# The shared expert's products behind the slot table, and unread products in TensorE's idle stretches

**Trace summary.** The page is one execution under the profiler, slowest core; times in us unless marked ns, Lnnn a source line. Parts: engine busy times, 40 slices in busy tenths (PEclk is TensorE's granted clock), DMA queues, the critical chain, the costliest instruction groups (busy, mean ns, idle before and its releaser), DMA issues.

```text
span 331.7 us, 5473 instructions
## 1 busy us (share of the span) xinstructions
PE 275.9 (83%) x1811; PEld 196.3 (59%) x1811; DVE 161.5 (49%) x414; ACT 147.5 (44%) x362; POOL 131.8 (40%) x123
## 2 busy tenths in 40 slices
PE   2858889999999999999999999869279999996000
PEld 2644667776778676887668788635236666663000
DVE  4293543436654185734452544285724545544233
ACT  3352764656567575676663444570023333331000
POOL 0660851987008940068920000000276554400773
PEclk9997999999999999999999999978959999999555
DMA  7930005100150000600007997110034444422253
GB/s 246 400 119 0 2 0 177 80 0 2 48 207 1 3 0 3 236 2 1 1 2 268 409 365 248 42 63 1 12 102 134 153 152 142 153 82 97 79 142 95
DMA packets 17594, 35.41 MB, mean 107 GB/s; under 512 B 2848, under 2 KB 10272, under 8 KB 17568
## 3 DMA queue, kind: packets, MB, share of 16 engines
q1 hardware_dynamic: 15264, 28.77, 24.2%
q0 software_dynamic: 2304, 6.29, 6.7%
HBM read 29.81 MB, written 5.24 MB: 106 GB/s over the span
## 4 chain that ended last, share of the span: by engine, by line
PE 71%; POOL 5%; issue 3%; DVE 2%; DMA 2%; ACT 2%; POOLq 0%; DVEq 0%
PE bank L596 10%; PE bank L533 9%; PE bank L512 8%; PE bank L461 5%; PE bank L503 5%; PE bank L483 4%; PE bank L614 4%; POOL ctT L1165 4%; PE bank L504 4%; PE bank L587 3%; PE bank L409 3%; PE bank L411 3%; PE bank L410 3%; PE bank L520 2%; PE bank L431 2%
## 5 line engine op out<-in xcount | busy, mean ns | idle before, releaser
L1160 POOL DMA_INDIRECT rope<-xn_rows,idx x32 | 30.4, 951 | 89.6 <-DVE idx L1067 70.2
L899 DVE TENSOR_REDUCE nmax<-bank 128x1 f32<-128x512 f32 x64 | 41.1, 683 | 30.6 <-PE bank L504 30.5
L318 POOL TENSOR_TENSOR rtmp<-abuf,rope 128x512 f32<-128x512 f32 x21 | 27.4, 1305 | 70.7 <-issue 53.4
L753 ACT ACTIVATE prob<-bank,nmax 128x512 f32<-128x512 f32 x48 | 32.7, 684 | 35.5 <-DVE nmax L899 35.4
L596 PE MATMUL bank<-wall,nmat 128*64 (+1 forms) x256 | 32.9, 401 | 0.0
L533 PE MATMUL bank<-pT,kvr 128*64 128x256 f32 x256 | 31.2, 385 | 0.0
L911 DVE COPY pT<-bank 128x512 f32<-128x512 f32 x32 | 21.8, 681 | 19.2 <-PE bank L512 18.9
L503 PE MATMUL bank<-kdup,qsp 128*128 128x512 f32 x64 | 28.5, 445 | 1.4 <-ACT prob L753 1.4
L321 POOL TENSOR_TENSOR roped<-rtmp 128x512 f32<-128x512 f32 x21 | 27.2, 1295 | 1.6
L461 PE MATMUL bank<-roped,gmat 128*128 128x512 f32 x48 | 24.4, 637 | 3.6 <-DVE msplit L871 2.7
L319 POOL TENSOR_TENSOR rtmp<-abuf,rope 128x512 f32<-128x512 f32 x21 | 27.3, 1302 | 0.0
(11 more groups left out here) (181 smaller groups left out, 497.9 us busy)
## 6 DMA issues: line engine op xcount, KB each, us to landing
wall<-in_w_exp SPq DMA_DIRECT2D x32, 384.0 KB, 7.0
y_rows<-nmat SPq DMA_DIRECT2D x32, 128.0 KB, 1.8
wring<-in_w_attn SPq DMA_DIRECT2D x16, 224.0 KB, 4.1
wring<-in_w_attn SPq DMA_DIRECT2D x4, 640.0 KB, 8.2
wring<-in_w_attn SPq DMA_DIRECT2D x4, 512.0 KB, 7.0
rope<-in_rope_q SPq DMA_DIRECT2D x1, 768.0 KB, 6.8
x_sb<-in_x SPq DMA_DIRECT2D x1, 512.0 KB, 3.7
xn_rows<-xn SPq DMA_DIRECT2D x4, 128.0 KB, 1.7
```

Of the source, the lines that this page charges most:

```text
L318: eng.tensor_tensor(t0.rearrange("p (b s) -> p b s", b=B), own.rearrange("p (b s) -> p b s", b=B), cos, ALU.mult)
L753: act.activation(probs[t % 4], s_ps[t % 3][:, :], ACT.Exp, bias=nmax[:, t:t + 1], accum_out=psum_e[:, t:t + 1]).then_inc(s_exp, 1)
L899: dve.tensor_reduce(nmax[:, t:t + 1], s_ps[t % 3][:, :], AX.X, ALU.max, negate=True).then_inc(s_max, 1)
L1160: pool.indirect_dma_start(xg[:, u % XG, :], None, xn_dram, bass.IndirectOffsetOnAxis(idx[:, 1, u:u + 1], 0)) \
```

**Old kernel.**

| | before |
|---|---|
| median of 3 runs | 332.89 us (332.48 to 334.05) |
| the profiled execution's own time | 333.78 us |
| its span | 331.7 us |
| TensorE (PE) busy | 275.9 us, 83% of the span |
| VectorE (DVE) busy | 161.5 us, 49% |
| ScalarE (ACT) busy | 147.5 us, 44% |
| GpSimd (POOL) busy | 131.8 us, 40% |
| TensorE's mean granted clock | 0.934 of full speed |

**Reference program.**

```python
x = x + _L0_xattn_ref(_layernorm(x), ctx_512, Wq, w_kc_q, w_kc_kv, W_qr, W_kr, Wo)
x = x + _L0_ffn_ref(_layernorm(x), gate_weight, e_score_correction_bias, w1, w3, w2, ws1, ws3, ws2)

# _L0_ffn_ref, x flattened to (512, 256)
topk_idx, topk_w = _noaux_tc_gate(x, gate_weight, bias)   # sigmoid, 2 of 4 groups, 4 experts, scaled by 2.5
combine = jnp.zeros((T, E), x.dtype).at[jnp.arange(T)[:, None], topk_idx].add(topk_w)
routed = sum(combine[:, e, None] * _swiglu(x, w1[e], w3[e], w2[e]) for e in range(32))
shared = _swiglu(x, ws1, ws3, ws2)      # silu(x @ ws1.T) * (x @ ws3.T) @ ws2.T
return routed + shared
```

**Patch.** Three things change in TensorE's program, and one in VectorE's.

- The shared expert's hidden products (`shared_hidden`) stand behind the products of the slot table rather than ahead of the counts. Its output products (`shared_out`) stand between the first transposes of gathered rows.
- `keep_busy(n)` issues n products of 512 columns in float32r whose result nobody reads: 6 while the rows are normalized, 14 before the counts, 9 where the shared output products were.
- The hidden products of the first two units come ahead of the transposes of the next two.
- VectorE multiplies the shared expert's gate behind the tables and the top weights.

```diff
--- before.py
+++ after.py
@@ -571,6 +571,11 @@
                                           rows[:, tt, dc * P:(dc + 1) * P], ident[:, :])
                 mm.then_inc(signal, 1)
 
+            def keep_busy(n):
+
+                for _ in range(n):
+                    pe.matmul(bank[0][:, :], kdup[:, 0, 0:P], kdup[:, 0, 0:L], start=True, stop=True)
+
             def logits_T(k):
 
                 for dc in range(ND):
@@ -620,6 +625,12 @@
                     mm = pe.matmul(sh_ps[w][:, :], w_shared[:, a:a + I], xT_f[:, dc, :], start=(dc == 0), stop=(dc == ND - 1))
                 mm.then_inc(signal, 1)
 
+            def shared_out(k):
+                for tt in range(2 * k, 2 * k + 2):
+                    mm = pe.matmul(sy_ps[k][:, (tt % 2) * D:(tt % 2 + 1) * D], sh_g[:, tt * P:(tt + 1) * P],
+                                   w_shared[:, 2 * ND * I:2 * ND * I + D], start=True, stop=True)
+                mm.then_inc(sh_mm, 1)
+
             for k in range(TT // 2):
                 pe.wait_ge(x1_done, k + 1)
                 rows_T(k, r_ps, x_sb, y_mm)
@@ -629,14 +640,11 @@
                 logits_T(k)
             pe.wait_ge(lgT_ev, 1)
             pe.transpose(g_ps, lgT, ident[:, :]).then_inc(lg_mm, 1)
+            keep_busy(6)
             for k in range(TT // 2):
                 pe.wait_ge(x2_n, 2 * k + 2)
                 rows_T(k, n_ps, xn, n_mm)
-            pe.wait_ge(n_ev, TT // 2)
-            pe.wait_ge(d_sh, 16)
-            shared_hidden(0, sh1_mm)
-            shared_hidden(1, sh3_mm)
-            pe.wait_ge(d_moe, 16)
+            keep_busy(14)
             pe.wait_ge(em_done, 1)
             for tt in range(TT):
                 mm = pe.matmul(cnt_ps, emask[:, tt, :], ones_e, start=(tt == 0), stop=(tt == TT - 1))
@@ -653,13 +661,7 @@
             pe.matmul(incl_ps, tri_i, over[0:E, 2, :], start=True, stop=True).then_inc(base_mm, 1)
             pe.wait_ge(cmp_done, 1)
             pe.matmul(eo_ps, ones_e[0:E, :], found[0:E, :], start=True, stop=True).then_inc(eo_mm, 1)
-            pe.wait_ge(sh_gated, 1)
-            for tt in range(TT):
-                mm = pe.matmul(sy_ps[tt // 2][:, (tt % 2) * D:(tt % 2 + 1) * D], sh_g[:, tt * P:(tt + 1) * P],
-                               w_shared[:, 2 * ND * I:2 * ND * I + D], start=True, stop=True)
-                if tt % 2 == 1:
-                    mm.then_inc(sh_mm, 1)
-
+            keep_busy(9)
             pe.wait_ge(eo_done, 1)
             over_w = []
             for u in range(0, NU, 8):
@@ -678,15 +680,27 @@
                     if k == NK - 1:
                         mm.then_inc(inv_mm, 1)
 
+            pe.wait_ge(n_ev, TT // 2)
+            pe.wait_ge(d_sh, 16)
+            shared_hidden(0, sh1_mm)
+            shared_hidden(1, sh3_mm)
             pe.wait_ge(d_ws, 16 * E)
             for j in range(NU // 2 + 2):
+                if j == 1:
+                    hidden(0)
+                    hidden(1)
                 if j < NU // 2:
                     x_rows(2 * j)
+                    if j == 0:
+                        pe.wait_ge(sh_gated, 1)
+                        shared_out(0)
                     x_rows(2 * j + 1)
+                    if j == 0:
+                        shared_out(1)
                 if j >= 2:
                     g_rows(2 * j - 4)
                     g_rows(2 * j - 3)
-                if 1 <= j <= NU // 2:
+                if 2 <= j <= NU // 2:
                     hidden(2 * j - 2)
                     hidden(2 * j - 1)
                 if j >= 2:
@@ -1087,12 +1101,12 @@
             dve.wait_ge(d_gate, 48)
             dve.wait_ge(d_moe, 16)
             route()
+            slots()
+            tables()
+            top_weights()
             dve.wait_ge(sh3_mm, 1)
             dve.wait_ge(sh_silu, 1)
             dve.tensor_tensor(sh_g, sh_ps[1][:, :], sh_s, ALU.mult).then_inc(sh_gated, 1)
-            slots()
-            tables()
-            top_weights()
             places()
             for tt in range(TT):
                 if tt % 2 == 0:
```

**Forecast.** Latency of a chain through VectorE's routing, TensorE's small products, gathers and first unit pairs bounds the start, TensorE the pair loop onward; 2.7 + 1.7 + 0.5 = 4.9 us won takes 332.9 to 328.0 us, range 326.6 to 330.3.

**Effect.** Faster: a run takes 1.1% less time than it did.

The changed kernel takes 329.29 us, median of 10 runs (327.29 to 330.14), against 332.75 us (330.96 to 334.19, 10 runs) for the kernel before. The ratio is 0.9886, 95% interval 0.9857 to 0.9916: 3.8 us faster by the ratio, 3.5 us by the medians. The forecast was 328.0 us, range 326.6 to 330.3, so the measured time lies inside it, 1.3 us above its middle.

What follows compares the result with a forecast made beforehand.

Steps and rivals of the forecast that it cites:

- The counts start 2.7 us earlier: Before the counts: with the shared expert's eight half-clock passes moved away, counting starts near 224.8 us, 2.7 us won.
- All of it reaches the first gather: From counts to pair loop: what is won before the loop should reach the end, so the full 2.7 us counts.
- likelier miss: Ahead of the counts: the 14 fillers run at half clock, costing 1 to 2 us of the gain; 329.5 us.
- The first pair at full clock: After the 4.56 us gather wait: first hidden pair 1.95 us, not 3.68, 1.7 won; transposes around it perhaps 0.5.
- The pair moved up: Between the gathers: the hidden pair goes before the next transposes, so little of the 2 us shared output products shows.

**Why the prediction was right, and where it was too high.**

**The main cause is TensorE's clock.** The change won 3.8 us (ratio 0.9886; medians 332.75 and 329.29 us) because TensorE no longer runs at 1.2 GHz in two places that set the end: in the shared expert's eight passes, which held up the counts (6.31 us), and in the first pair's hidden products (3.68 us, now 1.95). In the traces, counted from the last attention products, 4.21 us are won: 1.78 ahead of the first gather of rows and 2.43 behind it. The fillers, unread products that keep TensorE busy, and the moves each give a part alone: six fillers with nothing moved took 330.98 us (ratio 0.9929, 2.4 us faster), the moves with no filler 332.02 us (ratio 0.9962, 1.3 us faster). The sum, 3.7 us, is the whole within the intervals.

**The counts start 2.7 us earlier: right, though the moving did not need to do it.** The prediction said that counting waited for eight passes of the shared expert at half clock and would start 2.7 us earlier without them. It started 2.68 us earlier. But with six fillers alone and the eight passes left in place they took 3.70 us rather than 6.31, ended before VectorE had the expert mask that the counts need, and the counts started 2.59 us earlier. Moved without fillers, the counts also started 2.69 us earlier, and all of it was lost again behind them, nearly all at half clock: from the counts to the slot products 8.93 us passed in place of 7.24, the 64 slot products took 3.56 us in place of 2.06, and the first gather came 0.51 us later than before the change.

**All of it reaches the first gather: the step that failed.** The sum carried 2.7 us through to the gathers and so took the stretch from counts to row table at full clock, as it was before. It got 1.78 us; 0.90 are missing.

The larger part is the clock's: it fell to half near 225 us, in the counting products, and came back near 232, so the slot products took 2.68 us in place of 2.06, 0.62 us more. The kernel before had no such fall there; its clock had just come back during the shared passes.

The other 0.27 us are not the clock's: the product behind VectorE's `found` comparison starts 2.72 us behind the counts where it was 2.45, and it does so too in an execution whose clock read 1.00 up to that product. VectorE starts this comparison 0.45 to 0.46 us behind the end of the product that it waits for in all five traces with the moved order, and 0.18 to 0.19 us behind in the three without; what causes it stays open.

The size of the clock's part depends on the execution. With the first pair put back, and with 19 fillers in place of 14, the dip was over before the slot products, and only 0.27 us of the start won was lost up to the first gather. What lies ahead of the counts does not prevent the fall: with 19 fillers and only 0.27 us of idle time left, the clock fell all the same. In the trace the nine fillers in the dip are worth their place: without them the slot products took 3.63 us and the first gather came 1.01 us later. The kernel took 330.46 us (ratio 0.9910), which by itself is not clear of the whole change's 0.9886.

The prediction's likelier miss, 329.5 us, is near the measured 329.29, but that is luck: it had the 14 fillers run at half clock and delay the counts, and they ran at full clock, 3.43 us, and ended 1.41 us before the counts could start.

**The first pair at full clock: right, 2.43 us against 2.2 forecast.** The prediction said that the shared passes fit into the 4.56 us in which TensorE waited for gathered rows, would take about 3.2 us there, and would leave the clock up, so that the first pair's hidden products cost 1.95 us in place of 3.68. The passes took 3.70 us, since not all of the 6.31 that were halved had run at half clock (the clock of the kernel before came back in the window at 226 us, before they ended); it cost nothing, as 0.95 us of the wait was left. The pair took 1.95, and the time from the first gather to the first collect fell from 69.21 to 66.78 us. This part comes from the move: it stayed without any filler (66.83 us). Six fillers and 17 more in the same wait, with nothing moved, gave 68.00 us (331.00 us, ratio 0.9942), since the clock fell again between the gathered rows. There the moved kernel has the shared output products to do; that these are what holds its clock is likely, but no run moved them alone.

**The pair moved up: credited with keeping the cost of the output products hidden, but no gain could be measured for it.** With the pair back in its old place the kernel took 328.42 us (ratio 0.9853, interval 0.9805 to 0.9902, which overlaps that of the whole change), and though its trace is 0.25 us longer from gather to collect, a trace with the pair moved up and 19 fillers is as long (67.03 us).

**The size.** 4.9 us were forecast. The traces give 4.21, the difference being the 0.90 above less the 0.2 gained beyond the forecast behind the gather. The medians give 3.5 and the ratio 3.8; single executions of one kernel differ by up to 2.9 us (327.29 to 330.14), so one pair of traces does not fix the last half microsecond. Still open is whether the 14 fillers are needed beside the 6 and the 9, since no run left them out alone, and why the clock falls behind the counts. That is not the changed order alone: with nothing moved and six fillers one execution had the fall (the shared output products took 3.55 us) and one had not (1.99 us), with the same instructions for TensorE up to there.

The Trainium skill, page "TensorE: Matmul & The Clock Gate", section "What's actually happening", says that the monitor behind the clock runs free of the kernel's start, so that the point of a change varies from run to run. The traces agree: two kernels with the same instructions for TensorE up to that point lost the clock about 15 and 16 us behind the same landmark, and the first gather came 25.02 and 24.40 us behind it.

**What to carry to other kernels.**

Where TensorE waits on a chain of small steps, read the granted clock of the stretch beside the busy time: work that looks too long for its place may only be slow, and six unread products ahead of it can do what a reordering does. Where a gap is broken up by arrivals, try real work before fillers (here the first pair took 1.95 us with the moved work and 2.90 with 17 fillers, in one trace each), and reckon that a win in a start time is given back if what follows runs at half clock. Count two traces from a common landmark, not from zero.

**What the runs showed of the hardware.**

The clock also moved in code that the change does not touch. PE's timeline of the kernel before near its start, then that of the changed kernel:

```profile
12.04 0.77 PE L409 MATMUL bank<-xnT,msplit 128*128 128x512 f32 x1 [1.33 <-DVE msplit L871]
...
13.46 0.63 PE L409 MATMUL bank<-xnT,msplit 128*128 128x512 f32 x1
...
17.61 0.83 PE L437 MATMUL bank<-wring 128*128 128x128 f32 x6
```

```profile
11.94 0.47 PE L409 MATMUL bank<-xnT,msplit 128*128 128x512 f32 x1 [1.33 <-DVE msplit L885]
...
12.72 0.40 PE L409 MATMUL bank<-xnT,msplit 128*128 128x512 f32 x1
...
16.22 0.83 PE L437 MATMUL bank<-wring 128*128 128x128 f32 x6
```

The same 18 products take 5.57 us from the first start to the next line in one execution and 4.28 in the other, because the clock was up from the first of them in the changed kernel's, and only near the seventh in the other. That is nearly all of the 1.37 us by which the two traces differ before the change acts. In the eight traces of this case these products take between 4.28 and 6.40 us, in code that is the same in all, so they are likely a part of the spread between executions of one kernel.

The clock can return behind narrow products too: with the moves and no fillers, TensorE at half clock worked on 64 products of 32 columns from 233.96 us, and the eight wide passes that followed at 237.45 us ran at full clock, 3.70 us.
